# A graph network in one launch: GpSimd waits at every sixth scatter of the two sorts until that scatter has landed

## The edit

After every sixth scatter of a sort (c = 5, 11, ... 779, which is 130 times in each) GpSimd waits until that scatter's semaphore has reached the count that it has when this scatter has landed. The scatters, their order and their data stay the same.

```diff
+BURST = 6
...
 def scatter_by_source(pool, K, D, first, last):
 
     for c in range(first, last):
+        done = K["scattered"][2 + c % 2]
         pool.indirect_dma_start(out=D["slots_s"][:, :], out_offset=bass.IndirectOffsetOnAxis(ap=K["row_s"][:, c:c + 1], axis=0),
-                                in_=K["pays"][:, c, :], in_offset=None).then_inc(K["scattered"][2 + c % 2], 16)
+                                in_=K["pays"][:, c, :], in_offset=None).then_inc(done, 16)
+        if c % BURST == BURST - 1:
+            pool.wait_ge(done, 16 * (c // 2 + 1))
...
                 pool.indirect_dma_start(out=D["slots_d"][:, :], out_offset=bass.IndirectOffsetOnAxis(ap=row_d[:, c:c + 1], axis=0),
                                         in_=payd[:, c, :], in_offset=None).then_inc(K["scattered"][c % 2], 16)
+                if c % BURST == BURST - 1:
+                    pool.wait_ge(K["scattered"][c % 2], 16 * (c // 2 + 1))
```

## The computation

```python
edge_index = jnp.stack([src, dst])
h = jnp.maximum(_layernorm(x), 0.0)
x = x + _L0_gnn_ref(h, edge_index, edge_type_4, ...)    # messages by type, summed by dst, then a GRU
h = jnp.maximum(_layernorm(x), 0.0)
x = x + _L1_gnn_ref(h, edge_index, ...)                 # softmax over edges, summed by src
h = jnp.maximum(_layernorm(x), 0.0)
x = x + _L2_gnn_ref(h, edge_weight1, ..., src, dst, edge_type_64)   # 64 relations of 8 bases, summed by dst
h = jnp.maximum(_layernorm(x), 0.0)
x = x + _L3_gnn_ref(h, ..., edge_index)                 # three graph convolutions, summed by dst
```

## Baseline

| | before |
|---|---|
| median of 3 runs | 8717.98 us |
| the profiled execution, its time and its span | 8713.18 us, 8711.2 us |
| GpSimd busy, share of the span | 6134.8 us, 70% |
| TensorE matmul busy | 5047.1 us, 58% |
| VectorE busy | 4867.4 us, 56% |
| ScalarE busy | 2432.0 us, 28% |
| scatters by target, first and last start | 176.2 and 1183.6 us |
| scatters by source, first and last start | 1184.9 and 3186.7 us |
| first gather of layer 1's edges | 3201.54 us |

### One profiled run, no edit

One profiled execution on the slowest core, in us unless ns is written; L12 is line 12 of the kernel. 1 busy time (PEld: TensorE's weight loads), 2 busy tenths in 40 slices (PEclk: granted clock), 3 DMA queues, 4 the chain that ended last, 5 costly groups with the idle time before them and its releaser, 6 DMA issues. The chain is left out here.

```text
span 8711.2 us, 136222 instructions
## 1 busy us (share of the span) xinstructions
PE 5047.1 (58%) x31850; PEld 4287.7 (49%) x31850; DVE 4867.4 (56%) x15713; ACT 2432.0 (28%) x7482; POOL 6134.8 (70%) x6393
## 2 busy tenths in 40 slices
PE   7667637899570016655589999834444444444443
PEld 4336427788330015555469999833333333333333
DVE  9997825667452026666668888843333333333334
ACT  0001113445120017777558888600000000000000
POOL 2777777777777777777347777477776777767776
PEclk9977769999785557777799999855555555555555
DMA  1001112222300012222389999622222222222222
GB/s 40 3 3 35 36 37 55 55 55 55 94 16 16 1 24 53 54 54 54 71 316 384 384 385 387 256 57 53 53 53 60 53 53 53 53 59 53 53 53 60
DMA packets 374158, 803.40 MB, mean 92 GB/s; under 512 B 136011, under 2 KB 179341, under 8 KB 373374
## 3 DMA queue, kind: packets, MB, share of 16 engines
q0 software_dynamic: 296832, 702.37, 26.3%
q1 hardware_dynamic: 68286, 81.82, 2.8%
q10 hardware_dynamic: 8640, 14.44, 0.6%
HBM read 731.32 MB, written 66.88 MB: 92 GB/s over the span
## 5 line engine op out<-in xcount | busy, mean ns | idle before, releaser
L2090 POOL DMA_INDIRECT edge_rows<-tab,all_slots x2352 | 2219.8, 944 | 876.0 <-issue 715.9
L2147 PE MATMUL edge_psum<-edge_rows,edge_onehot 128*128 x4992 | 1258.2, 434 | 1710.7 <-DVE edge_onehot L2117 1545.6
L2147 PEld LDWEIGHTS edge_psum<-edge_rows,edge_onehot 128*128 128x128 f32 x4992 | 1091.5, 323 | 1877.2 <-issue 1877.1
L2127 DVE TENSOR_TENSOR acc_acc<-acc_acc,edge_psum 128x128 f32 x2496 | 716.7, 287 | 1823.6 <-PE edge_psum L2147 1552.8
L185 POOL DMA_INDIRECT edge_rows<-tab,acc_pair_src x832 | 835.3, 1004 | 496.8 <-issue 218.6
L1895 PE MATMUL edge_p_m<-edge_rows,edge_onehot 128*128 128x128 f32 x9984 | 1129.3, 276 | 42.8 <-ACT edge_rows L1827 39.0
L1895 PEld LDWEIGHTS edge_p_m<-edge_rows,edge_onehot 128*128 128x128 f32 x9984 | 1121.5, 193 | 50.6 <-issue 28.2
L536 POOL DMA_INDIRECT slots_d<-all_slots,pro_row_d x782 | 760.5, 972 | 401.5 <-issue 247.9
L1827 ACT ACTIVATE edge_rows<-edge_rows,edge_coef 128x128 f32<-128x128 f32 x3328 | 995.3, 387 | 170.4 <-DMA edge_rows<-tab,acc_pair_src 170.4
L185 POOL DMA_INDIRECT edge_rows<-tab,edge_slots x832 | 797.1, 958 | 267.2 <-issue 253.2
L192 POOL DMA_INDIRECT slots_s<-acc_pays,acc_row_s x782 | 757.9, 969 | 257.0 <-issue 246.7
(11 more groups left out here) (420 smaller groups left out, 8680.7 us busy)
## 6 DMA issues: line engine op xcount, KB each, us to landing
edge_rows<-tab,all_slots POOLq DMA_INDIRECT x2352, 2.5
tab<-tab_o SPq DMA_DIRECT2D x50, 512.0 KB, 2.6
edge_rows<-tab,edge_slots POOLq DMA_INDIRECT x832, 2.5
edge_rows<-tab,acc_pair_src POOLq DMA_INDIRECT x832, 5.9
tab_src<-all_x SPq DMA_DIRECT2D x50, 260.0 KB
all_x<-tab_src,all_slots POOLq DMA_INDIRECT x784
slots_d<-all_slots,pro_row_d POOLq DMA_INDIRECT x782
slots_s<-acc_pays,acc_row_s POOLq DMA_INDIRECT x782
```

The source lines that it names most:

```text
L2090: pool.indirect_dma_start(out=rows[:, (g % R3) * G + j, :], out_offset=None, in_=D[f"tab3_{layer}"][:, :], in_offset=bass.IndirectOffsetOn ...
L2127: v.tensor_tensor(at, at, psum[:, slot % 2, j * P:(j + 1) * P], ALU.add).then_inc(q["added"], 1)
L2147: m = pe.matmul(psum[:, slot % 2, j * P:(j + 1) * P], onehot[:, slot % 2, j, :], flat(rows[:, ds(values[j], 1), :]), start=True, stop=True)
```

## Forecast, written ahead of the run

The prediction took GpSimd's scatters to bound the kernel where the change acts. 256 waits at 1.12 us each, 287 us, added to 8718 us gave 9005 us, with a range of 8945 to 9070 us.

## Timing with the edit

Change in run time: +3.7%.

The kernel takes 9031.81 us (median of 8 runs, 9028.89 to 9042.85), where the kernel before took 8709.85 us beside it: a ratio of 1.0369, 95% interval 1.0358 to 1.0381, or 322 us more. The profiled execution has a span of 9040.4 us, 329.2 us more than the 8711.2 us of before. GpSimd's busy time is the same (6134.5 us, before 6134.8 us): what has grown is the time in which it stands idle.

A forecast was written before the change was run, and what follows sets the result against it.

The forecast's parts named there:

- Its mechanism: In both sorts, each of 260 added waits costs the time by which a landing comes later than the next scatter's usual start.
- its sum: Over both sorts, some 256 waits count: 243 us at least, 320 us at most, 287 us in the likeliest case.
- GpSimd's scatters set the end of both stages: Before each layer's edges, lengthening either row of scatters moves the end nearly one for one; nothing else there is near the path.
- No gain stood against it: In the scatters, no gain was seen: median 958 ns, shortest 952 ns, so a full queue isn't holding GpSimd back.
- The price of a quiet wait: At each wait after a scatter: 2.21 - 1.26 = 0.95 us, plus up to 0.3 us for GpSimd's restart; likeliest 1.12 us.
- the term of 1.12 us for every one of 256 waits: Over both sorts' waits, without four that may be hidden, the same likeliest price each time: 287 us in all.
- the four waits behind layer 0's gathers: After layer 0's gathers, these four of 260 waits may be hidden, so some 256 count.
- the landings would come within the gap: At the sorts' waits: landings within the 0.30 us gap, waits met almost at once, about 8720 us; within 0.2%: 0.03.

## Looking back

### Why the prediction was right

The prediction said slower, at 9005 us within 8945 to 9070 us; it is slower, at 9031.81 us. Its mechanism held; its sum was some 35 us short. The 322 us that were added lie just over the 320 us that the sum itself gave as the most; the time is still under 8718 + 320 = 9038 us because 8718 us was 8 us more than the kernel before took beside it. The stated range is wider than the sum's bounds, and the prediction names no term for that.

**The main cause.** At each of 260 places GpSimd stands idle until a scatter has landed, and begins the next one 2.39 us after the start of the one waited for, where it was 1.26 us; those idle stretches add 331.7 us over the usual gaps, and the time grew by 322 us. With the waits moved to the scatter two before, as many of them in the same places, the kernel took 8708 us beside 8713 us before: it is the landing that costs, not the wait. With twice as many waits, one at every third scatter, it took 9353 us, 639 us more.

**That GpSimd's scatters set the end of both stages held.** TensorE's idle time before layer 0's edges grew from 131.8 to 303.65 us and before layer 1's from 641.0 to 800.10 us. With the waits in the sort by target alone the kernel took 8863 us, 150 us more, so the other half is the sort by source. No gain stood against it, as the prediction had said: GpSimd's busy time stayed at 6134.5 us (6134.8 us before).

**The price of a quiet wait held.** A quiet wait here is one with less than 1.6 us of idle time. Its price was put at 1.12 us, from the 2.21 us between the last scatter's start and the load that SyncE issues upon it, less the 1.26 us from one scatter's start to the next, and 0.17 us, the middle of a guess of 0 to 0.3 us, for GpSimd's own start after a wait. The trace has 107 quiet waits by target with a mean of 1.44 us of idle and 113 by source with 1.41 us; less the gap of 0.30 us that is 1.14 and 1.11 us. The way to the price was sound; that the middle of the guess met it (2.39 - 2.21 = 0.18 us) was luck, since no row told how fast GpSimd goes on. In the kernel with each wait moved to the scatter one before, the trace tells the landing by itself, 2.1 us after the scatter's start. In the kernel after, by the times of the semaphores in its trace, the next scatter starts 0.27 us after the landing at every one of the 257 waits, quiet or long. The Trainium skill's page "DMA: Bandwidth & Descriptors", section "Anatomy of one DMA — SWDGE (gpsimd) path", puts a fixed cost of about 2.0 us on a DMA from GpSimd, most of it the confirmation of the write. The 2.1 us from start to landing are in line with the total; GpSimd is busy in the first 0.96 us of them, and no run here splits the rest.

**What was missed: the mean wait isn't the quiet wait.** The step of the sum that failed is the term of 1.12 us for every one of 256 waits, 287 us. It left out the long waits: 22 by target with a mean of 2.24 us of idle and 15 by source with 3.13 us, which add 22 x 0.80 + 15 x 1.72 = 43 us over quiet ones. In them the landing is late, since GpSimd goes on 0.27 us after it all the same. Most of them come where other transfers run. The windows of the kernel after (us; busy time and instructions of TensorE's matmuls and weight loads, VectorE, ScalarE and GpSimd; TensorE's granted clock, the share of the DMA engines in use, GB/s):

```profile
1100.00:1340.00 240.00, 0.00 (x0) 0.00 (x0) 0.00 (x0) 0.00 (x0) 157.81 (x166) 0.50 0.02 2
...
400.00:590.00 190.00, 135.27 (x693) 69.18 (x692) 185.57 (x1160) 0.00 (x0) 124.08 (x128) 0.88 0.03 3
...
700.00:1080.00 380.00, 269.28 (x2040) 212.28 (x2038) 311.08 (x1119) 40.90 (x92) 239.23 (x249) 0.80 0.12 36
...
2450.00:2540.00 90.00, 25.21 (x399) 18.60 (x399) 58.47 (x154) 1.49 (x4) 52.47 (x55) 0.51 0.68 197
...
2738.00:2748.00 10.00, 0.00 (x0) 0.00 (x0) 9.93 (x3) 0.00 (x0) 3.45 (x5) 0.50 1.01 276
2850.00:2861.00 11.00, 0.00 (x0) 0.00 (x0) 0.00 (x0) 0.00 (x0) 3.67 (x4) 0.50 1.13 273
```

From 1100 to 1340 us, with the DMA engines at 0.02, no wait is long. From 700 to 1080 us, while SyncE stores a table, 15 of 41 are. From 2450 to 2540 us, at 0.68 and 197 GB/s, all nine are, with 2.3 to 3.1 us of idle. The two longest, 5.63 and 6.48 us, end at 2746.32 and 2859.81 us, where the DMA engines are in use all the time (276 and 273 GB/s). The Trainium skill's page "DMA: Bandwidth & Descriptors", section "Latency and other measured facts", says that an access to HBM takes longer under load, which agrees in direction. That the traffic makes the waits long is read from where they fall; it wasn't tried by itself, and it isn't all: six of 22 waits from 400 to 590 us are long too, 1.71 to 2.20 us, at a share of 0.03, and their cause stays open.

**What was also missed: the four waits behind layer 0's gathers.** The prediction counted 256 waits and not 260, since these four might be hidden. The stretch from layer 0's first gather to the first scatter of the stage behind it grew by 4.4 us, from 1022.5 to 1026.9 us. With twice as many waits it is 1030.8 us, and with the waits in the sort by target alone, so none in this stretch, 1021.7 us. So GpSimd ends that stage too, and the four waits are paid.

**What did not come.** That the landings would come within the gap, so that the waits would be met at once, would have needed a landing by 1.26 us after the scatter's start. The landing came at 2.1 us. Only with each wait moved to the scatter one before are the quiet ones met in time (8734 us, 21 us over the kernel before), and only with two is hardly any felt (8708 us).

### What to carry to other kernels

Where the issuing engine sets the end of a stage, a wait for the last transfer issued costs the time until that engine goes on after the landing, less its usual step from one issue to the next. Here that is 2.39 - 1.26 = 1.13 us, each time, the same with a wait at every sixth transfer as at every third. If something has to be bounded by a wait, let it look back by more transfers than fit into a landing: here two, with a semaphore of its own, cost nothing measurable. To price such a wait from a profile, look for the place where another engine already waits for the same transfer and take start to start; then add for the stretches in which other transfers run.

### What the runs showed of the hardware

The price of a quiet wait didn't depend on what went before: it was 1.41 to 1.44 us of idle on average with three scatters since the last wait and with six, for records of 8 bytes (1.41 us) and of 24 bytes (1.42 and 1.44 us). The landing comes 2.1 us after the scatter's start, of which GpSimd is busy for 0.96 us, and GpSimd goes on 0.27 us after the landing. The tail was not expected: single waits hold GpSimd up for as much as 6.5 us, and with waits two scatters behind, thirteen of the 260 still held it up, one for 4.5 us.
